# Two projection units moved ahead of the first scores, hat pieces between position steps, three unread products ahead of two turns

**Profiler page.** How to read it: one execution, slowest core, us unless ns; L and a number is a source line. 1 busy time by engine, 2 the same in 40 slices (tenths; PEclk the granted TensorE clock), 3 DMA queues, 4 the chain that set the end, 5 groups by cost and what they waited for, 6 DMA issues and landing times.

```text
span 1007.3 us, 20104 instructions
## 1 busy us (share of the span) xinstructions
PE 711.4 (71%) x7939; PEld 508.9 (51%) x7939; DVE 545.9 (54%) x1224; ACT 326.2 (32%) x618; POOL 288.2 (29%) x358
## 2 busy tenths in 40 slices
PE   2777399979958999867797685665385479984060
PEld 2655044446637787645564464454284267763040
DVE  6674866754446666478446575586301424455421
ACT  1111356623210233455332553454031136551010
POOL 2222011112445655201145355001302102230605
PEclk9885599988979999978798667588578679996575
DMA  9200000000100000000031000000142500005162
GB/s 340 106 1 1 8 7 7 3 1 23 34 24 1 2 2 2 3 1 1 9 133 67 1 1 1 1 2 1 28 146 80 216 1 2 2 3 208 40 171 59
DMA packets 30636, 43.69 MB, mean 43 GB/s; under 512 B 8816, under 2 KB 22256, under 8 KB 30048
## 3 DMA queue, kind: packets, MB, share of 16 engines
q1 hardware_dynamic: 23872, 36.13, 10.5%
q0 software_dynamic: 1808, 4.07, 1.4%
q10 hardware_dynamic: 4880, 2.43, 0.9%
HBM read 34.58 MB, written 7.60 MB: 42 GB/s over the span
## 4 chain that ended last, share of the span: by engine, by line
issue 44%; PE 26%; POOL 12%; DVE 7%; POOLq 6%; DMA 2%; ACT 2%; DVEq 1%; ACTq 0%
PE PS L781 9%; POOL ln_rstd L1416 3%; POOLq L1540 3%; POOL X L1539 3%; PE PS L789 2%; POOLq L1415 2%; PE PS L842 2%; PE PS L808 2%; PE PS L939 2%; POOL hatm L1549 2%; PE PS L947 1%; PE PS L834 1%; POOL slots L1544 1%; POOL mx L1457 1%; PE PS L821 1%
## 5 line engine op out<-in xcount | busy, mean ns | idle before, releaser
L1414 POOL TENSOR_TENSOR ln_var<-ln_mv,eps_col 128x1 f32<-128x1 f32 (+1 forms) x66 | 16.6, 251 | 243.1 <-DVE ln_mv L1619 220.1
L888 PE MATMUL PS<-HT,wx 128*128 128x512 f32 x160 | 81.8, 639 | 1.5 <-ACT HT L1077 1.5
L781 PE MATMUL PS<-HT,arena 128*128 128x256 f32 x320 | 80.2, 401 | 1.9 <-ACT HT L1079 1.0
L1539 POOL TENSOR_TENSOR X<-X,arena 128x512 f32<-128x512 f32 x40 | 50.6, 1268 | 82.5 <-DVE arena L1612 82.4
L781 PEld LDWEIGHTS PS<-HT,arena 128*128 128x128 f32 x320 | 62.2, 200 | 15.3 <-issue 2.9
L379 PE MATMUL PS<-pack_const,H 128*128 128x128 f32 x96 | 21.9, 384 | 64.1 <-DVE H L1624 50.9
L1612 DVE TENSOR_TENSOR arena<-arena,PS 128x512 f32<-128x512 f32 x40 | 27.4, 686 | 62.0 <-ACT arena L1309 62.0
L1612 DVE TENSOR_TENSOR hatm<-PS,pack_const 128x512 f32<-128x512 f32 x64 | 41.1, 685 | 29.1 <-PE PS L781 29.1
L896 PEld LDWEIGHTS PS<-wx,arena 128*128 128x128 f32 x320 | 43.0, 198 | 25.0 <-issue 16.4
L1518 POOL TENSOR_TENSOR probs<-probs,rden 128x512 f32<-128x512 f32 x32 | 32.7, 1042 | 76.6 <-DVE rden L2027 76.2
L379 PEld LDWEIGHTS PS<-pack_const,H 128*128 128x128 f32 x96 | 17.0, 200 | 68.1 <-DVE H L1624 54.9
(11 more groups left out here) (401 smaller groups left out, 1718.3 us busy)
## 6 DMA issues: line engine op xcount, KB each, us to landing
arena<-in_w SPq DMA_DIRECT2D x16, 512.0 KB, 5.3
arena<-in_w SPq DMA_DIRECT2D x8, 1024.0 KB, 11.2
wx<-in_moe SPq DMA_DIRECT2D x20, 192.0 KB, 2.4
arena<-in_attn SPq DMA_DIRECT2D x1, 3072.0 KB, 16.3
slots<-hat SPq DMA_DIRECT2D x1, 2048.0 KB, 8.7
arena<-in_attn SPq DMA_DIRECT2D x1, 2048.0 KB, 7.7
probs<-slots SPq DMA_DIRECT2D x8, 256.0 KB, 3.6
outs<-hatm ACTq DMA_DIRECT2D x8, 256.0 KB, 2.8
```

The lines of the kernel that those rows point to most:

```text
L781: mm = pe.matmul(PS[:, (2 * (n % 2) + i) if rope else n % 4, 256 * c:256 * c + 256], weight[:, f * P:(f + 1) * P], tokens, start=True, sto ...
L888: mm = pe.matmul(bank(2 * h + i), wx[:, p, i], HT[:, 512 * h:512 * h + 512], start=True, stop=True)
L1539: pool.tensor_tensor(x, x, moe_t[:, h], ALU.add).then_inc(s["m_added"], 1)
```

**Starting point.**

- time, median of 3 runs: 1002.63 us (1001.17 to 1007.63)
- the profiled execution: its own time, its span: 1009.32 us, 1007.3 us
- mean granted PE clock, share of full speed: 0.818
- PE busy: 711.4 us (71%)
- PE weight loads: 508.9 us (51%)
- DVE busy: 545.9 us (54%)
- ACT busy: 326.2 us (32%)
- POOL busy: 288.2 us (29%)
- chain of waits: issue, PE, POOL, DVE: 44%, 26%, 12%, 7%

**Task.**

```python
x = x + attn0(norm(x))                    # a0
x = x + xattn0(ctx, ctx, norm(x), mask)   # x0: deformable; each query samples ctx at 5 computed
                                          #     points per head, with linear "hat" weights
x = x + experts0(norm(x))                 # f0: 8 experts, top 2, and a shared one
x = x + attn1(norm(x))                    # a1: causal, 16 heads of 64, with rotary positions
x = x + xattn1(norm(x), ctx, ctx)         # x1
x = x + experts1(norm(x))                 # f1: as f0, with a bias on the router
...                                       # a2, x2, f2, a3
x = x + xattn3(norm(x), ctx, ctx, mask)   # x3: 16 heads of 64, no rotary positions
x = x + experts3(norm(x))                 # f3
```

**Modification.** Three edits. On PE, in the function shared by a1 and x3, ten units instead of eight come ahead of the first scores, three instead of four between the scores and the first values, and three behind; DVE's order in a1 follows with the first scores taken after ten units. In x0 the function of the positions becomes a generator that yields between its steps, and the four pieces of tile 0 are finished after its 8th, 10th, 11th and 11th step instead of after all of them. Ahead of the turned input of f0 and of f1, PE multiplies the old HT by the identity three times, into a bank that nobody reads before it is written again.

```diff
+            def unread_products(n):
+                for _ in range(n):
+                    pe.matmul(bank(3), ident, HT[:, 0:512], start=True, stop=True)
...
                 rest_of_ht(name)
-                for n in range(8):
+                for n in range(10):
                     unit(n)
                 pe.wait_ge(s["b_wv_staged"], A64[name] // NT + 1)
                 scores(0)
-                for n in range(8, 12):
+                for n in range(10, 13):
                     unit(n)
                 values(0)
-                for n in range(12, 16):
+                for n in range(13, 16):
                     unit(n)
...
             deformable()
+            unread_products(3)
             layernorm_turn("f0")
...
             pe.wait_ge(s["rest_loaded"], 16)
+            unread_products(3)
             layernorm_turn("f1")
...
-                positions(0, 2, PS[0:NQ, 5, 0:256])
+                for _ in positions(0, 2, PS[0:NQ, 5, 0:256]):
+                    pass
                 stage(0, 0)
                 dve.wait_ge(s["off_ready"], 2)
-                positions(2, NT, PS[0:NQ, 6:8].rearrange("p b n -> p (b n)")[:, 256:1024])
-                for i in range(len(PIECES)):
+                second = positions(2, NT, PS[0:NQ, 6:8].rearrange("p b n -> p (b n)")[:, 256:1024])
+                for i, n in enumerate((8, 2, 1, 0)):
+                    for _ in range(n):
+                        next(second)
                     finish_hat(0, 0, i)
+                for _ in second:
+                    pass
                 slots(dve, slot)
...
                 dve.drain()
+                yield
...
-                for n in range(8) if rope else ():
+                for n in range(10) if rope else ():
                     unit(n)
                 take(0)
-                for n in range(8, 12) if rope else ():
+                for n in range(10, 12) if rope else ():
                     unit(n)
                 denominators(0)
```

**Forecast.** PE idles at stage heads, so what counts is how much earlier the first dependent product starts. Terms: 2.3 (x0) + 2.3 (a1) + 0.5 (x3) + 0.8 (f0, f1) = 5.9 us, so 996.8 us, range 989.5 to 1003.

**After the run.** Faster: a run takes 1.0% less time than it did.

The changed kernel takes 993.52 us (median of 4 runs, 992.86 to 994.95), the kernel before 1001.9 us beside it (median of 4). The ratio of the two is put at 0.9895, 95% interval 0.9865 to 0.9925, so 0.75% to 1.35% faster, or 10.5 us (7.5 to 13.5); the quotient of the two medians alone, 0.9916 (8.4 us), lies inside that interval.

The account below looks back on a forecast made before the run.

Parts of the forecast that it names:

- the likeliest case: Whole kernel: gains at x0, a1, x3, f0 and f1 sum to 5.9 us, so 996.8 us; within 1% had chance 0.77.
- x3's term: Start of x3: the units filling PE's wait are shorter than in a1, estimated gain 0.5 us.
- a1's term: Start of a1: two units fill PE's 2.81 us idle before the first scores; PE comes out about 2.3 us ahead.
- The unread products' term: f0 and f1: gain 0.9 us if the clock holds, loss 1 us if not; taken as 0.4 us each, 0.8 together.
- save 1.9 us: f0's first gate products, 3.75 us for four before, may run at the faster pace and save 1.9 us.
- The hat pieces' term: Start of x0: three position steps move behind tile 0's pieces, so PE's first sampling starts about 2.3 us earlier.
- The slots behind are a chain and keep the shift: x0 after the first sampling: the following slots form a chain, so the 2.3 us earlier start is kept.
- The way to a slower kernel that the prediction named: f0 and f1: unread products take 5.6 us, delay both turns some 4 us each; near 1008 us; over 1% slower, 0.05.

**Why the prediction's time held and its parts did not.**

The stages spoken of are x0 (deformable cross attention), f0 and f1 (experts), a1 and x3 (attention with 16 heads of 64, whose projections are cut into units) and f3 (the last experts). A stage's turned input is the end of the eighth transposition ahead of it. The time came out 993.5 us, within the forecast range of 989.5 to 1003, with the likeliest case, 996.8 us, 3.3 us too high. The direction and the kind of mechanism were right, idle starts of stages filled. The sizes of its terms were not: the gain it added up, 5.9 us, lies below the measured interval of 7.5 to 13.5 us. That the time fell into the range is in part luck, since a term that doesn't show in the time (the hat pieces) stood against terms that were too small. The chances put 0.77 on a change within 1% and 0.18 on a gain over 1%; the measured 1.05%, with an interval from 0.75 to 1.35, leaves open which it was.

**The main cause of the gain is the order of the projection units.** Alone, with no hat piece moved and no unread product, it took the kernel to 0.9915 of before (0.9879 to 0.995): 8.5 us of some 1,000. The prediction gave it 2.3 us in a1 and 0.5 us in x3.

**x3's term ("In x3 the units are shorter; I estimate 0.5 us") is the step that failed: with the order changed in x3 alone the kernel took 4.2 us less (0.9958, 0.9934 to 0.9983).** The prediction looked only at the filled wait at x3's start, and there it was near, 0.9 us. The rest stands at the other end of the stage, some 80 us later, where no instruction was moved. There the last output product takes 2.05 us at full clock in four traces with the new order, and 3.46 to 3.60 us in five with the old. With x3's order alone f3's router took 2.02 instead of 3.53 us, and f3's turned input was done 99.2 us behind x3's instead of 101.5. x3 and f3 together took 190.3 to 190.5 us in the four traces, 194.1 to 196.0 in the five.

That the clock does this to these products was shown by giving PE three unread products in the pauses there while the old order stayed: 2.05 and 2.02 us again, and 192.5 us for x3 and f3. The time of that kernel fell by 1.3 us, with an interval from 3.9 less to 1.3 more, so that the clock makes all of the 4.2 us is not shown. The Trainium skill ("TensorE: Matmul & The Clock Gate", section "HAM oscillation — how this bites in real kernels") says that a wait of PE can let its clock fall and that the next stretch then starts slow. The trace with the pauses filled agrees, though the pauses here, 0.74 and 1.21 us, are shorter than the waits in the skill's example.

What isn't shown is why the new order alone has this effect, since PE's pauses ahead of the fall are 0.74 and 1.21 us in both. The traces show when the clock falls: 95.4 to 95.7 us behind x3's turned input in all five traces with the old order, just after the last output product's start (95.2 to 95.3 us). With the new order that product starts earlier, 92.9 to 94.5 us behind, and no fall comes before its end; that the earlier start is the reason is argued, not shown. The Trainium skill ("TensorE: Matmul & The Clock Gate", section "What's actually happening") says that the monitor behind the clock doesn't restart with a kernel, so that the place of a change varies. Counted from x3's turned input it varied by 0.3 us here.

**a1's term, 2.3 us, was right for the filled wait; what it is worth in the time is less sure. With the order changed in a1 alone the kernel took 4.0 us less (0.996, 0.9927 to 0.9994), an interval that holds 2.3 too.** The second scores start 34.0 to 35.6 us behind the turned input in four traces with the new order, and 36.9 to 40.3 us in six with the old; in the trace of before it was 37.0 us. Behind that the clock plays in both directions. In both traces with the new order in a1 and neither hat pieces nor unread products, PE ran slowly for a stretch between a1's sixth and seventh scores (11.0 us between them instead of 9.4), and the last output product of a1 took 3.6 us instead of 2.05. So a1 as a whole took 129.8 and 130.0 us, before 129.6: what the filled wait gave was lost by its end. In the whole change that product took 2.05 us and a1 127.4 us, so there the 2.3 us stayed. In the two traces first spoken of f1, where nothing was changed, reached POOL's fourth sum in 23.7 us instead of 26.2. Where the 4.0 us come from was not settled.

**The unread products' term, 0.8 us for f0 and f1 together, looks too small in the whole change, and the time does not settle it:** alone they gave 1.7 us (interval 4.4 less to 1.0 more), and without them the rest of the change took 0.9934 of before instead of 0.9895, which makes them worth about 3.9 us there, though these two intervals overlap. The prediction's step that the first gate products "save 1.9 us" was right (3.75 to 1.95 us), but it counted only these. The router (3.42 to 1.85 us) and the second gate products (3.76 to 1.96 us) also ran at full clock. With PE held idle instead, in a kernel that made the transposes wait as long without any product, the first gate products took 3.75 us. The turned input that the products push back came 0.6 to 0.8 us later, where the prediction said 1 us. Against the gain stands a loss that the prediction did not have: with everything earlier, PE waits 2.6 us for the routing, its clock falls there, and the loop starts slowly. Counted from the last output product of the stage before, POOL's fourth sum comes after 24.6 us in f0 and 24.3 to 24.6 us in f1 in two traces with the products. Without them, PE's order there unchanged, seven traces spread over 24.0 to 26.7 and 23.7 to 27.3 us. The products cut off the slow cases rather than beat the fast ones.

**The hat pieces' term, 2.3 us, is right in x0 and missing in the time.** PE's first sampling starts 2.6 us earlier in x0, but alone the pieces took 1.0003 of before (0.9979 to 1.0027). The prediction's "The slots behind are a chain and keep the shift" holds to x0's end: from x0's turned input to the last output product it took 121.0 us in two traces with the pieces, and 124.0 to 124.1 us in the three without them in which the clock rose at the same place of x0's start. Over all traces, from x0's turned input to f0's, it is 123.0 to 124.9 us in three with the pieces and 124.7 to 128.1 us in seven without, so a single trace could miss it. Where the shift is lost afterwards was not found. In both traces with the pieces and without unread products f1 took 27.3 us to its fourth sum, the longest of the seven, so a part may go there; that is argued, not shown.

The way to a slower kernel that the prediction named, unread products at half clock, did not happen: the six instructions took 2.74 us, at full speed.

**What to carry to other kernels.**

Where one engine's clock depends on what it did before, a change of order is not worth its filled wait alone: look at the products at the end of the stage and in the next one, and compare their durations with those of the same products before, moved or not. The same new order went with a clock that stayed up at x3's end (2.05 us instead of 3.48 for the last output product) and, when changed in a1 alone, with one that fell at a1's (3.65 instead of 2.05). A stage whose time varies between traces (here 23.7 to 27.3 us for the same instructions in f1) makes the difference of two traces a poor measure; time each part alone, and use the trace to say what moved. A few unread products in a pause that ends with another engine's work anyway are cheap, 0.6 to 0.8 us of later input here, and can keep the following products at full speed.

**What was not expected of the hardware.**

The granted clock of PE can differ behind the same pauses: 1.00 over x3's last output product after waits of 0.74 and 1.21 us in the kernel with x3's new order, and 0.55 over the same product after the same waits in the kernel before. It can also fall behind one wait of 2.63 us that the unread products made longer by bringing everything ahead of it forward: 1.00 before it and 0.64 in the 4.7 us behind it. And the same instructions don't run at the same clock in every trace: with nothing changed in f0's own instructions, the second gate products took 3.76 us in five kernels' traces and 1.96 us in two.
